# Local attention with nine weighted slots in place of sixteen strips, and its turns on VectorE

## The edit

- The strips are replaced by nine slots of four input rows each, of which seven are weighted on GpSimd and two on VectorE. A slot serves the two output rows that lie inside it; a "mixed" slot, for the two rows between two slots, is put together from the lower half of one and the upper half of the next by transfers inside the on-chip memory (16 of them, 64 partitions x 8 KB each), with the tables for it (`tapsM`, `eM`) copied on ScalarE. Blocks run in the order A0, A1, M0, M1, A2, M2, A3, M3.
- The window sum uses 32-column matmuls, four heads side by side, 16 a unit for the 8 of before, and the sums of the softmax likewise. The result has the layout that lets VectorE's 32x32 transpose do the turn: TensorE's turns of `on` and ScalarE's copies of them are gone.
- One maximum per partition for the half image in place of one per strip; the exponential is taken straight from the logits' sums. The bias table comes ready from the host by a transfer, in place of ten GpSimd operations.
- The sum into x adds the shift (minus the mean of the old x) too, by four operations on VectorE for the one before; the copies `xs` of x minus its mean, on GpSimd and ScalarE, are gone. The weight tables `wc` are made on GpSimd after the slots.

```diff
         def load_x_sync(eng):
             xv = inp["x"].rearrange("(g b) c h w -> (b c) g (h w)", b=2)
-            for g in range(PAIRS):
+            for g in range(PAIRS - 1):
                 eng.dma_start(x[:, g, :], xv[:, g, :]).then_inc(load_x[g], 16)
+            eng.dma_start(x[:, PAIRS - 1, 0:HALF], xv[:, PAIRS - 1, 0:HALF]).then_inc(load_x[PAIRS - 1], 16)
+            eng.dma_start(x[:, PAIRS - 1, HALF:T], xv[:, PAIRS - 1, HALF:T]).then_inc(load_x3, 16)
             eng.dma_start(cst[:, :FIRST_CONST], inp["consts"][:, :FIRST_CONST]).then_inc(load_c, 16)
             eng.dma_start(pa[:, :], inp["pack_a"]).then_inc(load_a, 16)
+            eng.dma_start(taps[:, :, :, :].rearrange("p h r w -> p (h r w)"), inp["band"]).then_inc(load_band, 16)
...
+            eng.wait_ge(gn_rstd, 1)
+            V.tensor_tensor(simWs[:, :, :], simW[:, :, :], ga[:, :].unsqueeze(2).broadcast_to([P, PAIRS, 32]),
+                            ALU.mult).then_inc(simWs_ready, 1)
             gn_shift_dve(eng, 0)
-            V.tensor_tensor(simWs[:, :, :], simW[:, :, :], ga[:, :].unsqueeze(2).broadcast_to([P, PAIRS, 64]),
-                            ALU.mult).then_inc(simWs_ready, 1)
...
-            dve_link(eng, V.tensor_reduce(rmax[:, :], A["rel72"].rearrange("p (h j) -> p h j", j=WIN), axis=AXX, op=ALU.max))
-            dve_link(eng, V.tensor_scalar(rmax[:, :], rmax[:, :], -HEADROOM, None, ALU.add))
-            V.tensor_tensor(wrow[:, :, :, :], A["relT"].rearrange("p (r h x) -> p r h x", r=2, x=3),
-                            rmax[:, :].unsqueeze(1).unsqueeze(3).broadcast_to([P, 2, HEADS, 3]),
+            eng.wait_ge(load_band, 16)
+            flat = taps[:, :, :, :].rearrange("p h r w -> p h (r w)")
+            V.tensor_tensor(flat, flat, rmax[:, :].unsqueeze(2).broadcast_to([P, HEADS, 2 * W]),
                             ALU.subtract).then_inc(taps_in, 1)
...
         def taps_act(eng):
             eng.wait_ge(taps_in, 1)
+            flat = taps[:, :, :, :].rearrange("p h r w -> p (h r w)")
+            S.activation(flat, flat, ACT.Exp).then_inc(taps_ready, 1)
...
+        SLOTS, MIXED = 9, 8
+        E_ROWS = 20
+        ORDER = (("A", 0), ("A", 1), ("M", 0), ("M", 1), ("A", 2), ("M", 2), ("A", 3), ("M", 3))
+        UNITS = 2 * len(ORDER)
+        S_RING, M_RING, CONV_RING = 4, 4, 3
+        DVE_SLOTS = 2
+        LAST = len(ORDER) - 1
...
+        def slots_of(blk):
+            kind, p = ORDER[blk]
+            if kind == "M":
+                return 2 * p, 2 * p + 1
+            return tuple(a if a < 4 else a + 1 for a in (2 * p, 2 * p + 1))
+        def slot_ready(eng, k, hh):
+            if k < DVE_SLOTS:
+                eng.wait_ge(u_dve, DVE_SLOTS * hh + k + 1)
+            else:
+                eng.wait_ge(u_pool, 2 * (k - DVE_SLOTS) + hh + 1)
+        def slot_free(eng, k):
+            if k < S_RING:
+                return
+            old = k - S_RING
+            for blk, (kind, _) in enumerate(ORDER):
+                if kind == "A" and old in slots_of(blk):
+                    eng.wait_ge(cv_full, 2 * blk + 2)
+            for m in (old - 1, old):
+                if m >= 0:
+                    eng.wait_ge(m_full[m // 2], 64)
+        def mixed_free(eng, m):
+            if m >= M_RING:
+                eng.wait_ge(cv_full, 2 * [blk for blk, (kind, p) in enumerate(ORDER)
+                                          if kind == "M" and (m - M_RING) // 2 == p][0] + 2)
+        def weighted(k, hh):
+            heads = slice(hh * HH, (hh + 1) * HH)
+            e = eS[:, k, :, heads].rearrange("p b h -> p h b").unsqueeze(3).broadcast_to([P, HH, B, DH])
+            v = vS[:, k, :, :].rearrange("p q c -> p (q c)").rearrange("p (b d) -> p b d", d=DH)
+            return (uS[:, k % S_RING, heads, :].rearrange("p h (b d) -> p h b d", d=DH), e,
+                    v.unsqueeze(1).broadcast_to([P, HH, B, DH]))
...
+            G.memset(vcm[:, :, HP - 1:HP, :], 0.0).then_inc(pads, 1)
+            def weight(k):
+                eng.wait_ge(eS_first if k < 4 else eS_ready, 1)
+                eng.wait_ge(vS_ready, k // 2 + 1)
+                slot_free(eng, k)
                 for hh in range(2):
+                    G.tensor_tensor(*weighted(k, hh), ALU.mult).then_inc(u_pool, 1)
+            for k in range(DVE_SLOTS, SLOTS):
+                weight(k)
+        def mixed_sync(eng):
+            for k in range(SLOTS):
+                slot_ready(eng, k, 1)
+                for m, part in ((k, slice(64, P)), (k - 1, slice(0, 64))):
+                    if 0 <= m < MIXED:
+                        mixed_free(eng, m)
+                        eng.dma_start(uM[part, m % M_RING, :, :].rearrange("p h n -> p (h n)"),
+                                      uS[part, k % S_RING, :, :].rearrange("p h n -> p (h n)")).then_inc(m_full[m // 2], 16)
...
+            eng.wait_ge(eS_ready, 1)
+            S.activation(eM[64:P, :, :, :].rearrange("p k b h -> p (k b h)"),
+                         eS[64:P, 0:MIXED, :, :].rearrange("p k b h -> p (k b h)"), ACT.Copy)
+            S.activation(eM[0:64, :, :, :].rearrange("p k b h -> p (k b h)"),
+                         eS[0:64, 1:SLOTS, :, :].rearrange("p k b h -> p (k b h)"), ACT.Copy)
+            S.activation(tapsM[64:P, :, :, :].rearrange("p h r w -> p (h r w)"),
+                         taps[0:64, :, :, :].rearrange("p h r w -> p (h r w)"), ACT.Copy)
+            S.activation(tapsM[0:64, :, :, :].rearrange("p h r w -> p (h r w)"),
+                         taps[64:P, :, :, :].rearrange("p h r w -> p (h r w)"), ACT.Copy).then_inc(tapsM_ready, 1)
...
+            def denominators():
+                for kind in range(2):
+                    for h in range(HEADS):
+                        for r in range(2):
+                            o = PS[32 * (h % HH):32 * (h % HH) + 32, BK_O,
+                                   256 * (h // HH):256 * (h // HH) + 256].rearrange("p (k r b) -> p k r b", r=2, b=B)
+                            for part in range(2):
+                                if kind == 0:
+                                    e = eS[:, 5 * part:5 * part + 4, :, h]
+                                    blks = (0, 1) if part == 0 else (4, 6)
+                                else:
+                                    e = eM[:, 4 * part:4 * part + 4, :, h]
+                                    blks = (2, 3) if part == 0 else (5, 7)
+                                step = blks[1] - blks[0]
+                                view = o.rearrange("p (j s) r b -> p j s r b", s=2)
+                                ins = E.matmul(view[:, blks[0]:blks[1] + 1:step, :, r, :], (tapsM if kind else taps)[:, h, r, :],
+                                               e, start=True, stop=True, tile_position=(0, 32 * (h % HH)))
+                ins.then_inc(den_ps, 1)
+            denominators()
             def conv(i):
                 blk, hh = i // 2, i % 2
+                mixed = ORDER[blk][0] == "M"
+                if i >= CONV_RING:
+                    eng.wait_ge(on_ready, i - CONV_RING + 1)
                 else:
+                    eng.wait_ge(vS_ready, (2, 4, 5)[i])
+                if i == 2:
+                    eng.wait_ge(v_act, 3)
+                for s, k in enumerate(slots_of(blk)):
+                    if mixed:
+                        eng.wait_ge(m_full[k // 2], 64)
+                    else:
+                        slot_ready(eng, k, hh)
+                    for r in range(2):
+                        for h in range(HH):
+                            w = (tapsM if mixed else taps)[:, hh * HH + h, r, :]
+                            u_in = (uM[:, k % M_RING, hh * HH + h, :] if mixed else uS[:, k % S_RING, hh * HH + h, :])
+                            ins = E.matmul(PS[32 * h:32 * h + 32, 2 * (i % CONV_RING) + s, r * BD:(r + 1) * BD], w, u_in,
+                                           start=True, stop=True, tile_position=(0, 32 * h))
                 ins.then_inc(cv_full, 1)
...
+                eng.wait_ge(oT_ready, i + 1)
                 if hh == 0 and blk >= 2:
                     eng.wait_ge(x1_done, blk - 1)
                 if i == 0:
                     eng.wait_ge(den_ready, 1)
+                o4 = oT[:, i % 2, :].rearrange("p (s g two n) -> p two g s n", s=4, g=PAIRS, two=2)
                 for b2 in range(2):
                     ins = E.matmul(PS[64 * b2:64 * b2 + 64, BK_O + blk % 2, :], A["woT"].rearrange("p (a o) -> p a o", a=2)[:, hh, :],
+                                   o4[:, b2, :, :, :], start=(hh == 0), stop=(hh == 1))
                 ins.then_inc(wo_ps, 1)
             conv(0)
+            eng.wait_ge(v_act, 3)
+            for k in range(2, 5):
+                values_turned(k)
+            conv(1)
+            for i in range(UNITS - 2):
+                if i + 2 < UNITS:
+                    conv(i + 2)
+                project(i)
+            eng.wait_ge(on_ready, UNITS - 1)
+            turned(eng, 0)
+            turned(eng, 1)
```

(215 more changed lines are left out.)

381 lines of the change are left out of this document (114 added, 267 removed).

## The program it belongs to

```python
k, v = w_kv @ xn                         # (b, 32, H, W) each
sim = einsum('hld,bdxy->bhlxy', q * scale, k)
attn = softmax(unfold(sim, -max) + rel_pos_bias, over the 9 taps)
out = einsum('bhljxy,bdjxy->blhdxy', attn, unfold(v, 0))
x = x + w_out @ out                      # 256 -> 64 channels
```

## Baseline

| | us |
|---|---|
| three timed runs | 217.8, 219.01, 218.94 (median 218.94) |
| profiled execution, its own time | 221.18 |
| its span, slowest core (core 3) | 219.4 |
| spans of the eight cores | 214.9 to 219.4 |
| busy in the span: TensorE / VectorE / ScalarE / GpSimd | 188.9 / 149.9 / 99.4 / 102.0 |

### Its profile

How to read it: one execution, slowest core, us unless ns; L and a number is a source line. 1 busy time by engine, 2 the same in 40 slices (tenths; PEclk the granted TensorE clock), 3 DMA queues, 4 the chain that set the end, 5 groups by cost and what they waited for, 6 DMA issues and landing times. The chain is left out here.

```text
span 219.4 us, 3017 instructions; the slowest of 8 cores (214.9 to 219.4 us)
## 1 busy us (share of the span) xinstructions
PE 188.9 (86%) x1169; PEld 99.8 (45%) x1169; DVE 149.9 (68%) x218; ACT 99.4 (45%) x157; POOL 102.0 (46%) x63
## 2 busy tenths in 40 slices
PE   0979999999999999999899999977755647989992
PEld 0233576565656565677424343434432424523430
DVE  0676699988987973556524207999999999952501
ACT  2002943267773136534102549966765564801210
POOL 1006649999999730111100153468857576600000
PEclk9996999999999999999758999999999999999999
DMA  5970000000000000000002000320000000000001
GB/s 138 295 253 4 0 0 4 0 0 4 0 0 3 0 0 3 0 3 0 0 4 96 1 0 0 80 64 3 0 0 0 0 0 3 1 0 0 0 0 48
DMA packets 2190, 5.54 MB, mean 25 GB/s; under 512 B 384, under 2 KB 640, under 8 KB 2176
## 3 DMA queue, kind: packets, MB, share of 16 engines
q1 hardware_dynamic: 2096, 5.22, 8.3%
q10 hardware_dynamic: 80, 0.13, 0.2%
HBM read 4.30 MB, written 0.26 MB: 21 GB/s over the span
## 5 line engine op out<-in xcount | busy, mean ns | idle before, releaser
L1571 POOL TENSOR_TENSOR hc<-hS,cs 128x1024 f32<-128x1024 f32 x15 | 35.2, 2353 | 13.9 <-PE PS L1388 9.2
L656 POOL TENSOR_TENSOR ue<-eT,vT 128x1024 f32<-128x1024 f32 x14 | 39.3, 2846 | 4.7 <-ACT vT L682 4.7
L1562 DVE TENSOR_TENSOR_SCAN hS<-da,PS 128x1024 f32<-128x1024 f32 x16 | 36.6, 2286 | 1.8 <-ACT da L1494 0.4
L811 PE MATMUL PS<-ue,taps 128*64 128x256 f32 x256 | 31.2, 385 | 0.0
L706 ACT ACTIVATE oTs<-PS 128x1024 f32<-128x1024 f32 x16 | 16.4, 1026 | 29.3 <-PE PS L824 29.3
L1388 PE MATMUL PS<-cst,hc 128*128 128x128 f32 x104 | 14.2, 279 | 15.3 <-POOL hc L1571 15.3
L899 DVE TENSOR_TENSOR on<-PS,rdT 128x1024 f32<-128x1024 f32 x16 | 19.5, 1222 | 8.7 <-PE PS L811 6.9
L1501 ACT ACTIVATE cs<-PS 128x1024 f32<-128x1024 f32 x15 | 15.4, 1024 | 15.3 <-PE PS L1382 15.3
L811 PEld LDWEIGHTS PS<-ue,taps 128*64 128x64 f32 x256 | 17.0, 136 | 9.5 <-issue 2.5
L1388 PEld LDWEIGHTS PS<-cst,hc 128*128 128x128 f32 x104 | 11.3, 140 | 21.4 <-POOL hc L1571 21.2
L888 DVE TENSOR_TENSOR ue<-eT,vT 128x2048 f32<-128x2048 f32 x7 | 20.2, 2887 | 0.0
(11 more groups left out here) (297 smaller groups left out, 285.9 us busy)
## 6 DMA issues: line engine op xcount, KB each, us to landing
x<-in_x SPq DMA_DIRECT2D x4, 512.0 KB, 7.2
cst<-in_consts SPq DMA_DIRECT2D x1, 512.0 KB, 11.3
rope<-in_rope SPq DMA_DIRECT2D x1, 512.0 KB, 3.3
pb<-in_pack_b SPq DMA_DIRECT2D x1, 414.0 KB, 10.8
sel<-in_select SPq DMA_DIRECT2D x1, 256.0 KB, 11.3
stack<-xhi SPq DMA_DIRECT2D x4, 64.0 KB, 2.0
stack<-xmid SPq DMA_DIRECT2D x4, 64.0 KB, 2.0
stack<-xlo SPq DMA_DIRECT2D x4, 64.0 KB, 2.0
```

Source lines behind the costliest of these rows:

```text
L656: G.tensor_tensor(*weighted(s, slice(hh * HH, (hh + 1) * HH)), ALU.mult).then_inc(u_pool, 1)
L811: ins = E.matmul(PS[64 * e:64 * e + 64, BK_CV + 2 * (i % 2) + h // 2, (h % 2) * BD:(h % 2 + 1) * BD], taps[:, hh * HH + h, :, :], ue[:, (2 ...
L1562: V.tensor_tensor_scan(hS[:, n % RING, :], da[:, n % RING, :], banks(b_bank(n)), 0.0, ALU.mult, ALU.add).then_inc(scan_done, 1)
L1571: G.tensor_tensor(hc[:, n % HC_RING, :], hS[:, n % RING, :], cs[:, n % CS_RING, :], ALU.mult).then_inc(hc_done, 1)
```

## On the chip

Run time went up by 2.2%.

The changed kernel takes 224.32 us (median) where the kernel before took 218.97 us in the same job: ratio 1.0224, 95% interval 1.0157 to 1.029. It is slower by 2.2%, and the forecast said 216.5. Some executions of any of these kernels run some per cent longer, with some cores at a lower granted clock; the ratios here leave them out, the medians in us do not.

What follows compares the result with a forecast made beforehand. VectorE was to set the stage's pace: 34 (first division) + 54 (VectorE's work) + 3 (wait) + 1.5 (last projection) = 92.5 us, 2.5 earlier; less 0.8 for statistics, net about 2, giving 216.5 us, range 210 to 222.5.

Steps and rivals of the forecast that it cites:

- the sum: Changed stage: 34 + 54 + 3 + 1.5 us gives its end at 92.5 us, 2.5 us earlier than before.
- VectorE's work: In the changed stage: stays where it was, 53 to 55 us, as transposes of about 18.5 us replace 20.2 of weighting.
- done well before it is needed: GpSimd, forming the slots: its 14 half slots of 2.85 us each would be finished well ahead of their use.
- the strongest way to end slower: Transposes well over 1.2 us, or mixed slots' transfers holding TensorE's queue: half a microsecond a unit more, about 225 us.
- the first division: Start of the stage on VectorE: comes at about 34 us, where it came at 33.2 before.
- the second division: VectorE early in the stage: it waits some 3 us for the slots' values.
- the last projection: TensorE at the end of the stage: adds 1.5 us after VectorE's 54 us and the 3 us wait.
- a unit's window sum: TensorE: four 32-wide matmuls side by side keep its streamed columns; without turns a unit falls from 4.0 to 3.0 us.
- A transpose: The turn moved to VectorE: 16 transposes of 128x1024 at 1.0 to 1.2 us each, about 18.5 us.
- the sums into x: VectorE, 5.4 us before: they become four operations each, some 2 us more in all.
- VectorE as the limit: In the changed stage VectorE replaces TensorE in setting the pace, at about 3.2 us a unit.

## Afterwards

### Why the prediction was wrong

**The main cause.** The mixed slots are put together by 16 transfers of 512 KB inside the on-chip memory, and TensorE, VectorE and GpSimd waited for them. With an eighth of their bytes the kernel took 215.2 us for 224.3, a ratio of 0.979 to the kernel before for 1.022. Two things made them slow, each shown by undoing it alone. One is the order in the queue: the second mixed block (M1) waited 6.2 us, because a transfer that it needs stood behind one that waits for the window sums of the first (M0). With the two transfers of each slot swapped it waited 3.3 to 4.4 us and the ratio was 0.995. The other is their shape: 64 partitions at a time moved 226 GB/s with the transfer engines full; the same number of bytes over 128 partitions (and in rows of 4 KB for 8) moved 414, and the ratio was 0.995. Both together gave 0.983, and M1 did not wait. But 128 partitions at a time do not put together the slots that the layer needs. Of the kernels that compute the layer the swap alone is the best here: 218.6 us, within 1% of the kernel before.

**The step that failed** is the sum's silence on the transfers. The forecast added up TensorE's and VectorE's work and said that GpSimd would be done well before it is needed. It had no term for landing or for bandwidth. It named the transfers only as the strongest way to end slower, with 225 us, and gave that side 0.22. That sentence had the right mechanism for M1 (its transfer is issued only once M0 is through). Its time, 225 us for 224.3, is luck in part: it came from half a microsecond on every unit, where the loss sat in two waits, and M0's wait is not in it. The page before had a price, if for loads from outside the on-chip memory:

```profile
x<-in_x SPq DMA_DIRECT2D x4, 512.0 KB, 7.2
```

Four loads of 512 KB were in flight at once, and each took 7.2 us to land. In the change seven transfers were in flight ahead of M0, and M0 needs the first five: 2.6 MB, some 12 us at 226 GB/s. The first was issued at 31.6 us and the others from 34.4, when VectorE had formed its second slot. M0 started at 47.3; by then about 3.2 MB had moved (164 GB/s from 31 to 39 us, 226 from there), so the two transfers that M0 does not need took a share. TensorE was free 2.6 us earlier. M1 lost 6.2 us more.

The same in the sum's own terms, on the slowest core: from the first division at 34.9 us to the end of the last sum at 102.5 lie 67.6 us. VectorE was busy for 52.7 of them, where 54 had been forecast, and idle for 14.9, where the forecast had 3 for the second division and 1.5 for the last projection. With an eighth of the bytes the same stretch was 56.8 us, with 52.3 busy.

**GpSimd** did less work, as forecast (30.6 us in 14 half slots), but stood 23.2 us waiting, for a slot's buffer is free only when its halves have been moved. So it passed the delay on: it began slot 4, which M1 needs, at 47.35 us, after 11.1 us of waiting. Its last slot was done at 78.9 us and the block that needs it began at 80.7: 1.8 us to spare, where the forecast had seen much.

**What held.** The first division was forecast at 34 us and came at 34.9; the second came at 38.4, after a wait of 1.8 us where some 3 had been forecast. Four 32-wide matmuls do run side by side: a unit's window sum took 1.93 us at the full clock, for 1.95 before, and with a projection of 1.08 us a unit is the 3.0 us that was forecast. A transpose took 1.234 us, just over the 1.0 to 1.2 taken; the sums into x cost 8.7 us for 5.4, where 2 us more were forecast. The Trainium skill, "Vector Engine (DVE) Microarchitecture Reference", section 3.8, says of the transpose that it sustains one element per cycle per lane; in this trace it took 1.234 us for 1024 columns, 2% more than the division beside it with 1.214. With the transfers nearly taken away the ratio was 0.979, where 216.5 us, forecast for transfers that cost nothing, is 0.989.

**VectorE's work** was forecast at 53 to 55 us, said to be what it was before. The terms given for it add up to 45.4 us (19.5, 18.5, 5.4 and 2), so the rest had no row; before the change VectorE was busy for 49.6 us of the stage's 61.8. The 54 came near the measured 52.7, as reciprocals (3.6 us) and statistics (3.8 us) lie in the stretch too.

**VectorE as the limit** holds behind the waits: it was busy for all but 0.01 us between 68 and 91 us, and with transfers both swapped and wide it was busy for 54.1 us of a stretch of 57.4. It is not what made the kernel slower than before. With seven eighths of its turns left out, TensorE still waited 9.9 us for transfers, and the ratio was 1.015, overlapping the change's; the span of the median core fell by some 3 us. The granted clock fell to a mean of 0.74 in the window sums behind the first wait. Extra matmuls that kept it at 1.00 there, and in part behind the second wait, left the ratio at 1.025.

### What to carry to other kernels

When work is replaced by transfers, give them a line in the sum: bytes over the rate that the trace shows for that shape, plus every transfer that stands ahead in the same queue, plus what that one waits for. Put the transfer that the next block needs ahead of the one that waits for a buffer, and, where the data can be laid out so, let a transfer span all partitions, splitting along the other axis. Here they cannot without another layout of the slots, since a half that has to move lies in 64 partitions. An engine with little work is not early: ask which buffer it waits for.

### What the runs showed of the hardware

- Transfers inside the on-chip memory moved 226 GB/s at a full share when each spanned 64 partitions, although upper and lower halves took turns, and 380 to 414 GB/s (share 0.96 to 1.04) when each spanned 128, with rows of 4 KB for 8. The Trainium skill, "SBUF — State Buffer", section "Door 1: The DMA port swizzle", says that partitions 0 to 63 reach 8 of 16 ports, with about 218 GB/s for 436; this case's runs agree, with 226 GB/s 4% above its figure and 414 5% below.
- While VectorE and GpSimd both formed slots (24.5 to 34.4 us) a half slot took VectorE 2.55 us, where it took 1.16 with GpSimd idle before the change (4.63 us for four), and four took GpSimd 11.19 us, where four took 7.75 later, beside operations with one input in this memory. The Trainium skill, "SBUF — State Buffer", section "Who interferes with whom", says that a VectorE instruction with two inputs there contends with GpSimd's reads; the trace agrees, and shows both engines slowed. By an estimate from these numbers (9.96 us for 4.63) it made the first two slots, and so the first transfers, 4 to 5 us later. No run here takes it away, and it is there with an eighth of the bytes too.

```profile
24.48 9.96 DVE L913 TENSOR_TENSOR uS<-eS,vS 128x1024 f32<-128x1024 f32 x4 [0.65 <-ACT vS L716]
25.09 11.19 POOL L686 TENSOR_TENSOR uS<-eS,vS 128x1024 f32<-128x1024 f32 x4 [24.01 <-ACT vS L716]
...
47.35 7.75 POOL L686 TENSOR_TENSOR uS<-eS,vS 128x1024 f32<-128x1024 f32 x4 [11.07 <-DMA uM<-uS]
```
